# Graph network layer, gathers: the first four groups gather raw input rows and normalise them per edge, GpSimd sheds its list work, and the rows of 19 groups lie in idle memory

## What was changed

For the first four groups (`RAW`) GpSimd gathers rows of x itself, not of `table1`, by a copy of their indices that ScalarE's queue loads at the start. These rows are normalised per edge by VectorE and ScalarE, turned by TensorE and multiplied there by the upper half of W1, with b1 added by two small matmuls, in the same accumulation as the edge product; VectorE then copies the product where it added rows. The rows of the first 19 groups (`EARLY`) lie in tiles that are idle so early (the tile of the late pieces, that of h2, and a part of the sums of the first layer, which is cleared later), so that only from group 22 on a gather waits for `pre_made`. The list work of GpSimd goes to ScalarE and VectorE, and eight copies of lists from VectorE to ScalarE; memsets change engines.

```diff
+RAW = 4
+IN_H2 = 6
+EARLY = 19
+BOTH = 6
...
+        def flat_rows(g):
+
+            if g < RAW:
+                return late_all[:, g * ROWS:(g + 1) * ROWS]
+            if g < RAW + IN_H2:
+                return h2_all[:, (g - RAW) * ROWS:(g - RAW + 1) * ROWS]
+            at = N + HELD + (g - RAW - IN_H2) * ROWS
+            return nodes[:, at:at + ROWS]
+
+        def rows_of(g):
+
+            if g < EARLY:
+                return flat_rows(g).rearrange("p (t f) -> p t f", f=D)
+            return rows[:, g % RING, :, :]
...
             def load_late(n, c, q, fresh):
 
+                if n == 0:
+                    sp.wait_ge(pre_made, RAW)
...
         @block.gpsimd
         def _(pool):
...
-            pool.dma_start(w1a[0:D, :], w1[0:D, :]).then_inc(w1_loaded, 16)
-            pool.dma_start(w1a[D:D + 1, :], b1.rearrange("(o f) -> o f", o=1)).then_inc(w1_loaded, 16)
-            pool.wait_ge(consts_set, 6)
-            for c in range(CHUNKS):
-                pool.memset(nodes[D:DEG + 1, c * CN:(c + 1) * CN], 0.0).then_inc(pool_step, 1)
-            pool.wait_ge(pool_step, 3 + CHUNKS)
-            for c in range(CHUNKS):
-                pool.memset(hT[D:D + 1, c * CN:(c + 1) * CN], 1.0).then_inc(ones_set, 1)
-            pool.wait_ge(ones_set, CHUNKS)
-            pool.wait_ge(src_loaded, 80)
-            for h in range(2):
-                n = HALF[h]
-                pool.tensor_copy(src_f[0:n, h, :], src_i[0:n, h, :]).then_inc(src_made, 1)
...
+            def landed(g):
+
+                wait_count(pool, gathered[g % RING], (g // RING + 1) * 16 * T)
+
+            def fast_gather(g):
+
+                if g >= EARLY + RING:
+                    pool.wait_ge(pre_made, g - RING + 1)
+                elif g >= RING:
+                    landed(g - RING)
+                gather(x if g < RAW else table1, g, rows_of(g))
...
+            pool.wait_ge(idx_loaded, 32)
+            for g in range(RAW):
+                fast_gather(g)
             pool.wait_ge(kept_act, 4)
             for s in range(2):
                 pool.wait_ge(t1_stored[s], 16 * CHUNKS // 2)
-            for g in range(GROUPS):
-                gather1(g)
-            pool.wait_ge(pre_made, GROUPS)
+            for g in range(RAW, BOTH):
+                fast_gather(g)
...
             with pool.If(fast > 0):
-                pool.nop()
+                for g in range(BOTH, GROUPS):
+                    fast_gather(g)
+                pool.wait_ge(pre_made, GROUPS)
...
         @block.scalar
         def _(act):
...
+            act.dma_start(idx[:, 0, :], src[E - GE:E].rearrange("(p t) -> p t", t=T)).then_inc(idx_loaded, 16)
+            act.dma_start(idx[:, 1:RAW, :], src[0:(RAW - 1) * GE].rearrange("(g p t) -> p g t", p=P, t=T)
+                          ).then_inc(idx_loaded, 16)
...
             def fast_groups():
-                act.wait_ge(table_turned, 20)
+                square_raw(0)
+                root_raw(0)
                 keep_turned_ea(0, 0)
                 keep_turned_ea(1, 1)
+                keep_raw(0)
                 for s in range(GROUPS + 6):
                     if s < GROUPS:
                         for j in range(2):
                             keep_tiles(s, j)
                         make_hid_fast(s, s % TWO)
+                        if s + 1 < RAW:
+                            square_raw(s + 1)
                         for j in range(2, T // 2):
                             keep_tiles(s, j)
+                            if s + 1 < RAW and j == 2:
+                                root_raw(s + 1)
+                        if s + 1 < RAW:
+                            keep_raw(s + 1)
+                        if s == EARLY + 1:
+                            act.wait_ge(pre_made, EARLY)
+                        if EARLY < s <= EARLY + 5:
+                            clear_held(s - EARLY - 1)
...
+            def turn_raw(g):
+
+                pe.wait_ge(raw_dve, after_raw(RAW_DVE, "made", g))
+                for a in range(T // 2):
+                    last = pe.transpose(raw_bank[:, a * P:(a + 1) * P], flat_rows(g)[:, a * P:(a + 1) * P], ident[:, :])
+                last.then_inc(raw_turned, 1)
+
+            def make_raw_q(g, slot, bank):
+
+                wait_step(pe, eaT_kept, g)
+                pe.wait_ge(raw_act, after_raw(RAW_ACT, "kept", g))
+                for a in range(T // 2):
+                    to = bank[:, a * P:(a + 1) * P]
+                    pe.matmul(to, eaT[:, slot, a, :], w1b2[:, :], start=True, stop=False)
+                    pe.matmul(to, e_turned_kept[:, a, :], w1a2[:, :], start=False, stop=False)
+                    for i in range(2):
+                        last = pe.matmul(to[:, i * D:(i + 1) * D], ones[D:D + 1, :], w1a[D:D + 1, :], start=False,
+                                         stop=(i == 1))
                 last.then_inc(q_made, 1)
...
                 for s in range(GROUPS + 6):
                     if s < GROUPS:
                         for t in range(4):
                             build_tile(s, t)
-                        if s + 1 < GROUPS:
+                        if RAW <= s + 1 < GROUPS:
                             pe.wait_ge(pre_made, s + 1)
                             make_q(s + 1, (s + 1) % TWO, q_bank)
...
                         sum_hid(s, s % TWO)
+                        if s + 1 < RAW:
+                            turn_raw(s + 1)
+                            pe.wait_ge(pre_made, s + 1)
+                            make_raw_q(s + 1, (s + 1) % TWO, q_bank)
...
+            def add_fast(g):
+
+                slot = g % TWO
+                if g >= RAW:
+                    gathered_wait(dve, g, g % RING, 0)
+                else:
+                    dve.wait_ge(q_made, g + 1)
+                of = q_bank.rearrange("p (t f) -> p t f", f=D)
+                if g < RAW:
+                    dve.tensor_copy(pre[:, slot, :, :], of).then_inc(pre_made, 1)
+                else:
+                    dve.tensor_tensor(pre[:, slot, :, :], rows_of(g), of, ALU.add).then_inc(pre_made, 1)
...
             def fast_groups():
+                centre_raw(0)
+                make_quad(0)
+                variance_raw(0)
+                normalise_raw(0)
+                make_quad(1)
                 for s in range(GROUPS + 6):
                     if 1 <= s <= GROUPS:
                         add_sums(s - 1)
                     if s < GROUPS:
-                        add_product_fast(s)
+                        add_fast(s)
                         make_hot(s)
-                    if s == 0:
-                        make_quad(0)
-                        make_quad(1)
+                    if s + 1 < RAW:
+                        centre_raw(s + 1)
+                    if s == EARLY + 8:
+                        dve.wait_ge(sums_cleared, 8)
                     if s < GROUPS:
                         sum_hot(s)
...
                     for q in (2 * s + 2, 2 * s + 3):
                         if q < 2 * GROUPS:
                             make_quad(q)
+                        if q % 2 == 0 and s + 1 < RAW:
+                            variance_raw(s + 1)
+                            normalise_raw(s + 1)
```

More of the change, by code:

```diff
@@ L72, in piped, with unrolled @@
         step(c, c % unroll)
-def unrolled(count, stages, at, between):
+def unrolled(count, stages, between):
     for c in range(count + max(lag for lag, _ in stages)):
-        if c == at:
-            between()
+        if c in between:
+            between[c]()
         for lag, body in stages:
@@ L131, in build @@
     KEYS = NB * WT
-    PARAMETERS = 9
+    PARAMETERS = 11
     BADS = 2 * T + 6
@@ L249, in build @@
         x_all = sb("x_all", [NP, NB * D])
-        h2 = sb("h2", [NP, NB * D])
+        h2_all = sb("h2", [P, NB * D])
+        h2 = h2_all[0:NP, :]
         cent = h2[:, :]
@@ L357, in build @@
         assert len(late_sum) == BACK
+        ROWS = T * D
+        HELD = 2 * CN
+        HELD_END = HELD + (EARLY - RAW - IN_H2) * ROWS
+        assert RAW * ROWS <= LATE * QUAD * CW + 2 * QCOLS and IN_H2 * ROWS <= NB * D and ROWS <= 2 * BC
+        assert HELD_END <= N + W - WB and EARLY > RAW + IN_H2 >= BOTH > RAW and BOTH % RING == 0
+        def flat_rows(g):
[9 more added lines that the diff above has]
+            return rows[:, g % RING, :, :]
+        e_turned_kept = t_all[:, 1, 0:ROWS].rearrange("p (a e) -> p a e", e=P)
         ident = sb("ident", [P, P])
@@ L364, in build @@
         w1b2 = sb("w1b2", [P, P])
+        w1a2 = sb("w1a2", [P, P])
+        fill = sb("fill", [P, 1])
+        e_sum = sb("e_sum", [P, T])
+        e_mean = sb("e_mean", [P, T])
+        e_var = sb("e_var", [P, T])
+        e_std = sb("e_std", [P, T])
+        e_rstd = sb("e_rstd", [P, T])
         w2b = sb("w2b", [D + 1, D])
@@ L378, in build @@
         q_bank = pair[0][:, 1, :]
-        u_bank = pair[1][:, 0, 0:COLS]
+        raw_bank = pair[1][:, 0, :]
+        u_bank = raw_bank[:, 0:COLS]
         mid_bank = pair[1][:, 1, :]
```

(151 more changed lines are left out.)

61 lines of the change are left out of this document (29 added, 32 removed).

## The computation

```python
h = jnp.maximum(_layernorm(x, axis=-1), 0.0)
# first layer, for each edge
src_features = h[src]
msg_input = jnp.concatenate([src_features, edge_attr_64], axis=-1)
a = jax.nn.relu(msg_input @ W1 + b1)
messages = a @ W2 + b2
aggregated = jax.ops.segment_sum(messages, dst, num_segments=6250)
g = jax.nn.relu(jnp.concatenate([h, aggregated], axis=-1) @ U1 + c1)
x = x + g @ U2 + c2
# second layer
h = jnp.maximum(_layernorm(x, axis=-1), 0.0)
x = x + jax.ops.segment_sum(h[src] * edge_weight[:, None], dst, num_segments=6250)
```

## Where the time went without the edit

| what | value |
|---|---|
| time, median of 3 runs | 2263.26 us (2262.86 to 2263.72) |
| profiled execution, its own time | 2261.28 us |
| its span | 2259.5 us |
| TensorE busy | 1787.7 us (79%) |
| VectorE busy | 1634.8 us (72%) |
| GpSimd busy | 1608.2 us (71%) |
| ScalarE busy | 843.2 us (37%) |
| granted TensorE clock, mean | 0.937 |

### One profiled run, no edit

One profiled execution on the slowest core, in us unless ns is written; L12 is line 12 of the kernel. 1 busy time (PEld: TensorE's weight loads), 2 busy tenths in 40 slices (PEclk: granted clock), 3 DMA queues, 4 the chain that ended last, 5 costly groups with the idle time before them and its releaser, 6 DMA issues.

```text
span 2259.5 us, 52026 instructions
## 1 busy us (share of the span) xinstructions
PE 1787.7 (79%) x19448; PEld 1522.2 (67%) x19448; DVE 1634.8 (72%) x4933; ACT 843.2 (37%) x1470; POOL 1608.2 (71%) x1671
## 2 busy tenths in 40 slices
PE   6766676767776787778778877887988889999899
PEld 6555555555665666567667766776777678888787
DVE  7876677767776776777677777777777777877564
ACT  5333343434343434334343343434344333433211
POOL 7777777777777777777777777777777777777300
PEclk9988789988998899899999999999999999999999
DMA  4355556555764586378548755875876588578798
GB/s 105 119 170 181 181 174 203 189 171 174 245 207 140 184 264 207 116 226 255 195 130 259 246 165 165 256 228 150 247 242 193 153 265 260 163 227 263 228 303 286
DMA packets 375605, 459.58 MB, mean 203 GB/s; under 512 B 77256, under 2 KB 297688, under 8 KB 371766
## 3 DMA queue, kind: packets, MB, share of 16 engines
q1 hardware_dynamic: 317274, 401.51, 53.7%
q0 software_dynamic: 51776, 53.07, 9.8%
q10 hardware_dynamic: 6300, 1.60, 0.3%
HBM read 281.45 MB, written 174.54 MB: 202 GB/s over the span
## 4 chain that ended last, share of the span: by engine, by line
POOL 69%; issue 22%; PE 7%; DMA 2%; DVE 1%; ACT 0%; SPq 0%; POOLq 0%
POOL rows L780 69%; PE pair L1266 2%; PE pair L1046 1%; PE pair L1290 1%; DMA stage<-tail 1%; PE pair L1280 1%; PE pair L1034 0%; PE pair L1298 0%; DMA late_piece<-adjacency 0%; PE pair L1162 0%; PE pair L1272 0%; DMA rows<-table,idx 0%; PE pair L1180 0%; DVE mean L1386 0%; DMA x_all<-in_x_dram 0%
## 5 line engine op out<-in xcount | busy, mean ns | idle before, releaser
L780 POOL DMA_INDIRECT rows<-table,idx x1616 | 1568.8, 971 | 494.6 <-issue 492.3
L906 ACT COPY stage<-pair 128x600 f32<-128x600 f32 x808 | 538.5, 667 | 874.2 <-PE pair L1147 805.7
L1147 PE MATMUL pair<-bld 128*128 128x300 bf16 x4848 | 753.1, 307 | 5.8 <-DVE bld L1599 5.7
L1599 DVE TENSOR_SCALAR bld<-iota_key,key 128x300 bf16<-128x300 f16 x1616 | 585.7, 362 | 78.1 <-PE pair L1147 76.3
L1147 PEld LDWEIGHTS pair<-bld 128*128 128x128 bf16 x4848 | 547.5, 117 | 136.8 <-issue 12.6
L1609 DVE TENSOR_TENSOR bld<-bld,part 128x512 bf16<-128x512 bf16 x1212 | 478.3, 395 | 0.0
L1107 PE MATMUL pair<-w1b,rings 128*128 128x128 f32 x1616 | 255.0, 307 | 254.3 <-DVE rings L1575 253.7
L1575 DVE TENSOR_TENSOR rings<-rows,pair 128x512 f32<-128x512 f32 x202 | 138.8, 687 | 411.4 <-DMA rows<-table,idx 407.5
L1107 PEld LDWEIGHTS pair<-w1b,rings 128*128 128x128 f32 x1616 | 224.8, 214 | 289.3 <-DVE rings L1575 286.7
L1180 PE MATMUL pair<-late_piece,h 125*64 125x192 f32 x1856 | 200.3, 335 | 115.7 <-issue 101.4
L1162 PE MATMUL pair<-stage,h 125*64 125x96 f32 x4230 | 232.9, 252 | 0.0
(11 more groups left out here) (155 smaller groups left out, 1120.1 us busy)
## 6 DMA issues: line engine op xcount, KB each, us to landing
late_piece<-adjacency SPq DMA_DIRECT2D x232, 480.0 KB
rings<-in_edge_attr_dram SPq DMA_DIRECT2D x202, 256.0 KB
adjacency<-stage SPq DMA_DIRECT2D x14, 2160.0 KB
rows<-table,idx POOLq DMA_INDIRECT x1616
tail<-stage SPq DMA_DIRECT2D x101, 240.0 KB
stage<-tail SPq DMA_DIRECT2D x50, 480.0 KB, 5.9
adjacency<-stage SPq DMA_DIRECT2D x10, 1920.0 KB
adjacency<-stage SPq DMA_DIRECT2D x10, 1680.0 KB
```

Of the source, the lines that this page charges most:

```text
L780: pool.indirect_dma_start(out=rows[:, slot, t, :], out_offset=None, in_=table, in_offset=bass.IndirectOffsetOnAxis(ap=idx[:, g, t:t + 1], ...
L906: act.copy(tiles[:, g % STAGE, :, 2 * j * WT:2 * (j + 1) * WT].rearrange("p h (o w) -> p o h w", w=WT), build_pair[i % 2][:, :, 0:KEYS].re ...
L1147: last = pe.matmul(build_pair[i // 2 % 2][:, t % 2, 0:KEYS], hot_w[q % 2][k][:, :, u], hot_key[q % 2][:, u, :], start=(k == 0), stop=(k == ...
L1599: return dve.tensor_scalar(hot_key[q % 2][:, u, :], iota_key[:, :], key[:, g, t + u:t + u + 1], None, ALU.is_equal)
```

## On the chip

Faster: a run takes 1.3% less time than it did.

| | before | after |
|---|---|---|
| time, median | 2263.54 us (8 runs, 2259.74 to 2265.36) | 2231.84 us (7 runs, 2229.56 to 2239.43) |
| ratio, 95% interval | | 0.9868 [0.9854, 0.9882] |
| span of the profiled execution | 2259.5 us | 2237.3 us |
| GpSimd busy | 1608.2 us | 1580.8 us |
| VectorE busy | 1634.8 us | 1644.2 us |

The kernel became faster by 1.3%, 29.9 us by the ratio (2263.54 x 0.0132). The profiled execution (2239.15 us) is one of the longest of the changed kernel, so its span lies only 22.2 us under that of before.

A forecast was written before the change was run, and what follows sets the result against it. GpSimd's gathers were taken to set the pace nearly end to end; 40 us of earlier start less a stall of about 14 us gave 26 us gained, hence 2237 us against 2263 before, range 2223 to 2250.

The forecast's parts named there:

- The main cause: GpSimd: 32 gathers start before the table is there, needing 40 us, from about 7 to 48 us; no gather gets cheaper.
- What bounds the kernel: GpSimd's gathers hold the chain of waits nearly end to end, 51.19 to 2091.09 us; what follows the last is untouched.
- The lead: First gather of the table, still near 51 us, is that of group 4, so the end would come 40 us earlier.
- The limit of the lead: From group 22 on, gathers wait until group g-3 is added; they stall once, 8 to 21 us, then are slower again.
- The first add: VectorE's first add moves from 78.85 to 87 us, because normalisation and two quads now come ahead of it.
- The raw groups: The four groups gathering rows of x cost 10 to 13 us each, their product following the sums on TensorE.
- The groups behind them: VectorE, left alone without waits for rows, needs about 7.7 us a group; group 19 is added at 241 to 254 us.
- The gathers were to reach group 22: GpSimd would start group 22 at 51 + 18 x 10.1 = 233 us.
- The sum: Whole kernel: 40 us less a stall of about 14 is 26 us gained, hence 2237 us.
- The way to the other side: Raw groups 20 us each, consumers 9 us a group, group 19 added 69 us late: 2292 us; slower given 0.06.

## Looking back

### Why the prediction was right

The forecast was 2237 us, within 2223 to 2250; measured were 2231.84 us.

**The main cause.** The change is worth what it lets the gathers start early. Indirect gathers of 1.27 us, issued by GpSimd one after the other, hold all but the last part of this kernel; 32 of them now run from 5 to 51 us, while the table of normalised rows is still being made. With these early gathers and the normalisation per edge that goes with them taken out, and the rest of the change left in, the kernel took 2265.88 us, 1.0002 [0.9991, 1.0012] of the time before. Less list work on GpSimd and more room for rows are worth nothing by themselves, since GpSimd then waited for the table, 46.2 us long. That the early gathers need the list work gone was not tested.

**What bounds the kernel: right but for the last part.** The chain was read as gathers nearly from end to end, with nothing behind them touched. After the change they run on at 10.2 us a group, as before, and what they gain or lose reaches the end almost whole: a stall lengthened by 20.9 us, through less idle memory for the rows, made the span 19.5 us longer. But in the changed kernel's two traces the chain that ended last leaves the gathers at 1748 and at 1951 us and stays with TensorE and its loads of late pieces from there on, though the gathers run until 2084 us. Before, it kept to them until 2091 of 2112 us. What this costs stands under the sum.

**The lead: 40 us forecast, 37.4 us measured.** The first gather of the table was put at 51 us, where it stood before. It came at 54.24 us. Without the early gathers and their normalisation it stood at 50.70 us, so they cost 3.5 us of their own lead: the ten stores of the table were issued 3.6 us later, and slower, 19.00 us in place of 16.48. They use the same DMA engines, whose busy share from 30 to 50 us was 0.52 with them and 0.38 without; that this sharing is what slows the stores is the likely reading, not a separate test.

**The limit of the lead: right in kind, and at the right group.** The forecast was one stall, before group 22, the first that must wait until a group (19) is added, and the gathers the slower side again behind it. The trace shows one wait of 7.24 us there (8.99 us in a second trace), and none later. The stall was put at about 14 us, between 8 and 21. Four terms of it were off and partly cancelled, so that the sum came out as near as it did owes something to luck.

- The first add was put at 87 us and came at 90.31. (The sum itself has a small slip: 87 us and four groups of 10 to 13 us make 127 to 139 us, and not 125 to 138, for group 4, which was added at 145.12.)
- The raw groups, the four that gather rows of x, were put at 10 to 13 us each and took 15.8 us. VectorE stood idle for 25.9 us until TensorE had multiplied the raw rows, since that product follows the sums of the group before and adds b1 by matmuls of its own. Without these matmuls the raw groups took 13.0 us, the stall vanished, and the time was 2226.08 us.
- The groups behind them were put at 7.7 us and took 7.04 us. The 7.7 came from taking the waits for rows out of a stretch in which VectorE also waited 12.3 us for TensorE. Over the 15 groups from 4 to 19 this gave back some 10 us, so that group 19 was added at 250.65 us, inside the 241 to 254 forecast.
- The gathers were to reach group 22 at 233 us and reached it at 244.4 us: 3.2 us from the later table, most of the rest from groups 4 and 5, which took 12.4 and 13.6 us. The pace of 10.1 us a group leaves such groups out, and it is a little short: it took 2091.09 us, the last gather of the chain, for the last of all, which began at 2111.35 us, so the true pace before was 10.2 us.

**The sum.** 37.4 us of lead less a stall of 7 to 9 us makes 28 to 30 us, against 26 forecast and 29.9 us by the timed ratio. The traces themselves gained 22.2 and 23.8 us, being executions at the long end of the range. From the start of the last gather to the end the seven traced executions take 146 to 154 us, and this spread makes up the rest. It goes with the point at which the chain leaves the gathers: the longest, 153.8 us, is the one that leaves them earliest (1748 us), the shortest, 146.1 us, the one that keeps to them up to the last gather (without the matmuls that add b1), and before the change it was 148.1. So in five of the seven TensorE, and no longer GpSimd alone, holds the end. What puts TensorE behind in one execution and not in another was not tested, and the kernel without early gathers shows it too (chain on the gathers until 1982 us, 151.2 us), so the early start is not the cause by itself.

**The way to the other side** asked for 20 us a raw group and 9 us for the others, a stall of 69 us. The raw groups went part of that way; the others, at 7.04 us, did not.

### What to carry to other kernels

When one queue of equal transfers holds the chain from end to end, its start is worth as much as its pace: look for transfers whose inputs are there earlier than the stage that feeds the rest, even if they cost other engines more. A head start is kept only as far as buffers reach until the consumers have caught up; compute the time at which the first buffer must be free again, from the consumers' own pace with their waits taken out, and the difference is a stall paid once. Extra work in the first steps is then not free, though every engine has slack over the whole kernel: here 64 tiny matmuls made that stall. And a queue that holds the path most of the time need not hold its end: follow the chain of the changed kernel as well, to see which engine takes over.

### What the runs showed of the hardware

**VectorE stretches a gather.** A gather takes GpSimd 0.94 us as a rule; the one issued at 47.09 us took 4.01 us and ended at 51.10 us. VectorE's timeline in that stretch of the changed kernel:
```profile
47.29 1.28 DVE L1608 TENSOR_SCALAR stage<-stage 102x1024 f32<-102x1024 f32 x2
48.49 1.28 DVE L1613 TENSOR_SCALAR stage<-stage 102x1024 f32<-102x1024 f32 x2
49.70 1.28 DVE L1617 TENSOR_SCALAR stage<-stage 102x1024 f32<-102x1024 f32 x2
50.90 2.34 DVE L1621 SCALAR_TENSOR_TENSOR rings<-stage 102x1024 f32<-102x1024 f32 x2
```
The gather lasted until the third pair, which are list operations that the change moved to VectorE, was done (50.98 us), and all five traces with raw gathers have it, at 4.01 to 4.08 us. In the kernel without raw gathers the first gather of the table began at 50.70 us, as the third pair ended, met the list operations behind it and took 4.58 us. The Trainium skill, GPSIMD Engine Reference, section "Key points", says that GpSimd shares its SBUF interfaces with VectorE and contends with VectorE instructions that are in a 2-port performance mode or have two inputs in SBUF. The trace agrees that the two get in each other's way, with 4.01 us beside 0.94; it does not show in which mode VectorE ran.

**The column of the granted clock can mislead near the start.** In one trace it read 1.00 from 46 to 95 us and in another 0.50, for executions whose transposes took 433 and 431 ns alike, against 272 ns later. The trace that read 1.00 holds no record of the clock ahead of 92.8 us. The mean length of one known instruction was the surer sign of which of its two levels, 1.2 or 2.4 GHz, TensorE was at. And 44 transposes in a stretch that was idle in the changed kernel's first trace raised it until 60 us only (0.96 from 52 to 60 us); from 60 to 80 us it read 0.50 again.
